# The low parts of the attention probabilities, taken on GpSimd instead of VectorE

**Trace summary.** The page is one execution under the profiler, slowest core; times in us unless marked ns, Lnnn a source line. Parts: engine busy times, 40 slices in busy tenths (PEclk is TensorE's granted clock), DMA queues, the critical chain, the costliest instruction groups (busy, mean ns, idle before and its releaser), DMA issues.

```text
span 264.6 us, 3813 instructions; the slowest of 8 cores (261.4 to 264.6 us)
## 1 busy us (share of the span) xinstructions
PE 231.1 (87%) x1296; PEld 190.9 (72%) x1296; DVE 169.9 (64%) x409; ACT 117.0 (44%) x246; POOL 78.0 (29%) x75
## 2 busy tenths in 40 slices
PE   6598999889797999988779888987788998799995
PEld 2397999889686878975567567865545666688885
DVE  3437766866875466666986667576887575454441
ACT  2444654444662233436169922125187963221310
POOL 6425756737224421312110022121010011022130
PEclk9999999979999999999999999999999999799999
DMA  5622644534660000000000010000000000000000
GB/s 123 214 79 81 134 139 129 117 81 127 176 205 30 0 4 0 4 28 2 0 1 4 0 40 0 2 0 0 0 4 0 0 4 0 0 0 22 0 0 22
DMA packets 7075, 11.72 MB, mean 44 GB/s; under 512 B 912, under 2 KB 2192, under 8 KB 7056
## 3 DMA queue, kind: packets, MB, share of 16 engines
q1 hardware_dynamic: 6768, 11.34, 15.7%
q10 hardware_dynamic: 288, 0.13, 0.2%
HBM read 11.21 MB, written 0.26 MB: 43 GB/s over the span
## 4 chain that ended last, share of the span: by engine, by line
PE 57%; DVE 22%; issue 7%; ACT 6%; DMA 2%; POOL 2%; DVEq 2%; POOLq 1%; SPq 0%; ACTq 0%
PE acc L550 3%; PE acc L552 3%; PE acc L551 3%; PE g_ps L504 3%; DVE bank L1011 3%; PE g_ps L506 3%; PE g_ps L505 3%; DVE rows L916 3%; PE u_ps L504 2%; DMA stage<-in_w 2%; PE g_ps L529 2%; PE u_ps L506 2%; PE bank L497 2%; PE u_ps L505 2%; PE g_ps L530 2%
## 5 line engine op out<-in xcount | busy, mean ns | idle before, releaser
L1078 POOL TENSOR_TENSOR hid<-hid,R 128x512 f32<-128x512 f32 x24 | 31.9, 1330 | 122.6 <-DVE hid L870 115.1
L750 ACT ACTIVATE hid<-g_ps 128x512 f32<-128x512 f32 (+1 forms) x40 | 22.2, 555 | 69.5 <-PE g_ps L506 48.4
L870 DVE SCALAR_TENSOR_TENSOR hid<-hid,g_ps 128x512 f32<-128x512 f32 (+1 forms) x40 | 25.2, 631 | 24.7 <-ACT hid L750 24.7
L550 PE MATMUL acc<-wd_hi,h_hi 128*128 128x256 f32 x96 | 28.0, 292 | 0.0
L551 PE MATMUL acc<-wd_lo,h_hi 128*128 128x256 f32 x96 | 27.0, 282 | 0.0
L552 PE MATMUL acc<-wd_hi,h_lo 128*128 128x256 f32 x96 | 26.9, 280 | 0.0
L1069 POOL TENSOR_TENSOR gu_lo<-stage,gu_hi 128x512 fp32r<-128x512 f32 x16 | 20.7, 1303 | 9.5 <-ACT gu_hi L729 9.4
L1069 POOL TENSOR_TENSOR wd_lo<-stage,wd_hi 128x512 fp32r<-128x512 f32 x12 | 15.6, 1298 | 23.3 <-ACT wd_hi L729 23.3
L853 DVE TENSOR_TENSOR h_lo<-t_ps,h_hi 128x512 fp32r<-128x512 f32 (+1 forms) x32 | 20.9, 652 | 2.1 <-ACT h_hi L729 1.9
L504 PE MATMUL g_ps<-gu_hi,xt_hi 128*128 128x512 f32 x48 | 20.4, 424 | 2.0 <-DVE gu_lo L853 1.6
L891 DVE TENSOR_TENSOR hid<-u_ps,hid 128x512 f32<-128x512 f32 x24 | 16.5, 686 | 8.0 <-POOL hid L1078 6.4
(11 more groups left out here) (217 smaller groups left out, 589.4 us busy)
## 6 DMA issues: line engine op xcount, KB each, us to landing
stage<-in_w SPq DMA_DIRECT2D x36, 256.0 KB, 2.9
X<-in_x SPq DMA_DIRECT2D x4, 128.0 KB, 3.7
stage<-in_qkv SPq DMA_DIRECT2D x2, 192.0 KB, 2.4
proj_in<-in_proj SPq DMA_DIRECT2D x1, 256.0 KB, 7.0
X<-in_mask SPq DMA_DIRECT2D x1, 256.0 KB, 2.4
out_y<-X SPq DMA_DIRECT2D x2, 128.0 KB, 2.2
X<-in_mask SPq DMA_DIRECT2D x1, 192.0 KB, 2.4
const<-in_const ACTq DMA_DIRECT2D x1, 96.5 KB, 3.1
```

The costliest lines, as they stand in the source:

```text
L550: nc.tensor.matmul(dst, h_hi[:, n % 2, cut_s], w_hi, start=(j == 0 and s == 0), stop=False)
L750: nc.scalar.activation(hid[:, n % 2, 0:cols], g_ps[:, 0:cols], ACT.Tanh, scale=0.5).then_inc(tanh_done, 1)
L870: v.scalar_tensor_tensor(h, h, 1.0, g_ps[:, 0:cols], ALU.add, ALU.mult).then_inc(gated, 1)
L1078: tt(h, h, R[:, t:t + 1, :].broadcast_to([P, IC, E]), ALU.mult).then_inc(weighted, 1)
```

**Timings so far.**

| | before |
|---|---|
| median of 3 runs | 266.52 us (265.97 to 267.57) |
| profiled execution | 266.5 us, span of its slowest core 264.6 us |
| PE busy | 231.1 us, 87% of the span |
| DVE (VectorE) busy | 169.9 us, 64% |
| ACT (ScalarE) busy | 117.0 us, 44% |
| POOL (GpSimd) busy | 78.0 us, 29% |

**Task.**

```python
def reference(x, ...):
    x = x + 0.5 * ffn(layernorm(x))
    x = x + attn(layernorm(x))
    x = x + 0.5 * ffn(layernorm(x))
    return x

# in attn: NH = 16 heads, NKV = 4 key/value heads, HD = 16
scores = einsum('bhqd,bhkd->bhqk', q, k) / sqrt(HD)
scores = where(causal, scores, finfo.min)
attn = softmax(scores, axis=-1)
y = einsum('bhqk,bhkd->bhqd', attn, v)
```

**Change tried.** The branch of the step "lo" leaves VectorE's program and stands in GpSimd's, with the same wait, operands and semaphore. ORDER is the same.

```diff
-                elif name == "lo":
-                    q = BLOCKS.index(at)
-                    dve.wait_ge(*is_taken(("st", *at)))
-                    p_hi, p, p_lo = prob_of(at)
-                    lo(p_lo, p, p_hi).then_inc(prob_done, 1)
...
+                elif name == "lo":
+                    pool.wait_ge(*is_taken(("st", *at)))
+                    p_hi, p, p_lo = prob_of(at)
+                    tt(p_lo, p, p_hi.bitcast(F32), ALU.subtract).then_inc(prob_done, 1)
```

**Estimate beforehand.** No engine was taken as full; the fixed-order block loop bound both attention stretches, with GpSimd's queue then setting the pace. The terms +1.3 +2.0 -1.5 = +1.8 us gave 268.3 us, range 265.0 to 271.3.

**Outcome.** Slower: a run takes 1.9% more time than it did.

| | before | changed |
|---|---|---|
| median | 267.02 us (4 runs, 265.97 to 267.57) | 271.67 us (4 runs, 270.75 to 273.36) |
| ratio | | 1.0186, 95% interval 1.0124 to 1.0248 |
| profiled execution, span of its slowest core | 266.5 us, 264.6 us (core 0) | 273.36 us, 271.6 us (core 6) |

What follows compares the result with a forecast made beforehand.

Steps and rivals of the forecast that it cites:

- the term of the first stretch: First attention stretch, near 138 to 153 us: twelve subtractions at 1.35 us each on GpSimd against 1.25 apart, 1.3 us longer.
- The early start: First stretch: GpSimd can start about a microsecond earlier, VectorE being busy when the first exponential was ready, then loses it again.
- The second stretch: Attention near 193 to 218 us: 2.0 us lost on GpSimd, 1.5 us back from VectorE's freed time.
- GpSimd's queue: Second stretch: seven slower subtractions plus a 1.3 us weighing, last block 0.6 us later, two weighings behind subtractions; 2.0 us lost.
- VectorE's relief: VectorE's time on the chain comes back and the second half can begin earlier; 1.5 us back, as GpSimd's queue sets the pace.
- The first seven subtractions: Second stretch, starting 193.96 to 203.04 us: 7 x 1.35 + 1.3 is 10.8 us on GpSimd, against 9.8 on VectorE.
- the 1.26 us at 195.92: Second stretch: time one subtraction held VectorE on the chain, counted among what comes back, 1.5 us in all.
- The way to the other side: Second stretch as VectorE's own chain: 16 subtractions less, GpSimd's latency hidden, give 3 us, 263.5 us; faster by over 0.5%: 0.15.
- TensorE stops for a late subtraction, and everything behind it: Both attention stretches: blocks run in fixed order, so a late subtraction stops TensorE; each arrives about 0.6 us later.

**Why the prediction was wrong.**

The forecast was 268.3 us, 1.8 more than the 266.5 then known for the kernel before; the kernel took 271.67 where before took 267.02. The direction was right, the size was not, and only 0.83 us of the loss came about in the way that the prediction gave for it.

**The main cause.** In the attention of O0, the first of the two stretches, two single steps met GpSimd's new work. VectorE's 8-column subtraction of the low parts of the minima, on which TensorE waits, ran beside GpSimd's first probability subtraction and took 1.15 us instead of 0.17; and a weighing of 1.28 us stood ahead of O0's last subtraction in GpSimd's queue, where before the two had run on two engines. TensorE waited for both, and behind each wait its granted clock fell to 0.50, 1.2 GHz, for a time on most cores. With the first subtraction held until the small step was done and the weighing put behind the last subtraction, all 28 still on GpSimd, the kernel took 267.64 us against 267.24 before, a ratio of 1.0020 (0.9997 to 1.0044). The stretch of O0, from the weighing at its start to the normalisation behind it, went from 24.36 us before to between 28.4 and 30.3 with the change and to 25.2 with the two edits.

**The step that failed** is the term of the first stretch, sized at 1.3 us from 1.35 us per block against 1.25. It measured 4.1 to 5.9 us. The pace it spoke of was there and small: with the two edits GpSimd's twelve subtractions started 1.31 us apart, and the stretch was 0.83 us longer. Left out were the two collisions, 0.94 and 1.13 us, and the clock behind them, up to 1.50 and 1.44. The trace of before held both places: at the start the small subtraction at 137.87 us, with a cast just ahead of it that took 0.75 us beside a weighing, and at the end a weighing at 152.43 beside the last subtraction at 152.26. The prediction put a weighing into GpSimd's queue for the second stretch alone.

**The early start.** The prediction took GpSimd to begin about a microsecond sooner than VectorE did, as a gain. It did begin sooner: 1.2 us after the start of the weighing, where VectorE began 2.1 us after it. That put it 0.15 us ahead of the small step. With GpSimd's first subtraction held back until that step was done, O0's first product with V started 3.3 us after the weighing instead of 4.3 to 5.7: the earlier start was a loss.

**The second stretch,** the attention of O1. Forecast: 2.0 us lost to GpSimd's queue, 1.5 back from VectorE's relief, 0.5 net. Measured from the weighing ahead of it to the normalisation behind it, 44.14 to 44.16 us on seven cores before and 44.24 to 44.29 after, 0.1 net; and with O1's 16 blocks alone on GpSimd the kernel took 267.25 us, a ratio of 1.0003. The net was near enough, but both terms look too large. The first seven subtractions, forecast at 10.8 us against 9.8, took 10.27 from the first start to the last end (200.77 to 211.04 us) against 9.77. And of the relief, the 1.26 us at 195.92 was part of a subtraction that took 1.40 us instead of 0.69, beside a weighing. What each term was worth at the end of the stretch was not measured.

**The way to the other side**, 3 us back in the second stretch because VectorE had 16 subtractions less there, did not come about: that half of the change gave nothing.

**"TensorE stops for a late subtraction, and everything behind it"** was right where a subtraction came late enough: the chain of waits runs through the weighing and the last subtraction of O0, and what was lost by the normalisation behind O0 is still lost later, as the 20.15 us that follow it are the same. But twelve subtractions that each took 0.6 us longer cost the stretch only 0.83 us. What the sentence missed is that such a stop costs more than its own length. With only the weighing put behind the last subtraction, the one core that kept its clock at the start took 26.13 us for the stretch and those that lost it 27.63; with only the small step protected it was 26.32 on the three cores that kept their clock at the end and 27.76 on the others. That is 1.4 to 1.5 us on top of a wait that had grown by about one microsecond.

The Trainium skill, "GPSIMD Engine Reference", section "8. Key points", says that GpSimd shares its SBUF interfaces with VectorE and contends with VectorE instructions that have two SBUF inputs. The traces agree: the small step, both inputs in SBUF, took 1.15 us beside GpSimd's subtraction and 0.17 when GpSimd's start was held behind it, while the subtraction that reads PSUM ran beside GpSimd at 0.68 us, its length before.

**What to carry to other kernels.**

In this kernel the cost of moving work to an idle engine lay in single steps at the ends of one stretch, 2.1 us and the clock behind them, more than in its pace in the middle, 0.83. So look up what the receiving engine already has next to the first and the last piece, and put what nobody waits for behind what somebody does. Look also at which small steps of the other engine, with operands in SBUF, now run beside the moved work, and hold the moved work back a little where such a step is waited for. And where TensorE is the one that waits, reckon with a fall of its clock: here 1.2 to 1.5 us, on five to seven of eight cores, for each wait that was about a microsecond longer.

**What the hardware showed that was not expected.**

- A VectorE step of 128x8 elements from SBUF took 1148 ns instead of 175 when a GpSimd subtraction of 1.25 us started 0.15 us ahead of it, and ended about when that one did. The kernel before shows the same: the cast ahead of the small step takes 0.75 us beside the weighing, and the cast of the first half took 0.17; and one `prob_lo` subtraction, started while a weighing ran, took 1.40 us against 0.69 (timeline of before, core 0):

```profile
195.33 1.30 POOL L1078 TENSOR_TENSOR hid<-hid,R 128x512 f32<-128x512 f32 x1 [13.05 <-DVE hid L870]
...
195.77 1.40 DVE L853 TENSOR_TENSOR prob_lo<-prob,prob_hi 128x512 fp32r<-128x512 f32 x1
```

- It goes the other way too: the weighing at 152.43 in the kernel before, started 0.17 us behind VectorE's last subtraction, took 1.67 us where the others took 1.26 to 1.30.
- An idle time of 2.31 or 2.32 us at the start lowered TensorE's clock on six of eight cores in the changed kernel and on seven of eight in the run with the weighing moved; 1.34 or 1.35 us in the same place never did, in 32 core records (before, first subtraction held, both edits, O1's blocks alone).
- At the end of the stretch a shorter idle time was enough: 1.09 to 1.11 us, with one of 0.77 us soon behind it, lowered the clock on 5 of 8 cores in the changed kernel and on 5 of 8 with the first subtraction held. The 0.77 us without the 1.1 ahead of it never did, in 32 core records. So the length of one idle time does not say whether the clock falls. Why some cores kept it, at either place, was not found.
